# Expert routing moved into the aggregation, and eight static expert groups of 336 rows

### What does this kernel compute?

```python
# _L0_gnn_ref: out[row] += deg[row]^-0.5 * deg[col]^-0.5 * (LN(x) @ W.T + b)[col], then x = x + out
# _L0_ffn_ref, on LN(x):
logits = jnp.einsum('bsd,ed->bse', x, gate_w)
probs = jax.nn.softmax(logits, axis=-1)
topk_probs, topk_idx = jax.lax.top_k(probs, 2)
oh = jax.nn.one_hot(topk_idx, 8, dtype=x.dtype)
h = jax.nn.gelu(jnp.einsum('bsd,fed,bske->bskf', x, w1, oh) + jnp.take(b1, topk_idx, axis=0))   # 512 wide
y = jnp.einsum('bskf,def,bske->bskd', h, w2, oh) + jnp.take(b2, topk_idx, axis=0)               # 1024 wide
out = jnp.sum(y * topk_probs[..., None], axis=-2)
```

### What does the change do?

The routing is done tile by tile among the products of the aggregation. A tile's rows are scattered straight to their places in a buffer of 8 x 336 rows (rows beyond 336 of an expert go to a spare place). The buffer is filled with zeros first. The experts become eight static groups of three times 112 rows; the first layer has weights stationary and 336 rows moving, so that its output is already turned and the bias goes into the activation; the second bias is added as the result leaves. If an expert has more than 336 rows, the eight groups run again in further passes.

```diff
+UNIT = 112
+GROUP = 3 * UNIT
-        rows = nc.dram_tensor("rows", (NP, 2 * D), F16, kind="Internal").ap()
-        results = nc.dram_tensor("results", (ST * P, D), F32, kind="Internal").ap()
+        rows = nc.dram_tensor("rows", (NP, D), F32, kind="Internal").ap()
+        xs = nc.dram_tensor("xs", (8 * GROUP + 2 * NP, D), F32, kind="Internal").ap()
+        results = nc.dram_tensor("results", (8 * GROUP, D), F32, kind="Internal").ap()
...
# front, SyncE
+                        sp.wait_ge(blank, 1)
+                        for r in range(3):
+                            sp.dma_start(xs[7 * r * P:7 * (r + 1) * P, :].rearrange("(r p) d -> p r d", p=P),
+                                         m32.unsqueeze(1).to_broadcast([P, 7, D])).then_inc(filled, 16)
...
# front, GpSimd
+                        def send(j):
+                            pool.wait_ge(placed, j + 1)
+                            for i in range(2):
+                                pool.indirect_dma_start(xs[:, :], bass.IndirectOffsetOnAxis(ap=place_i[:, j, i:i + 1], axis=0),
+                                                        m16[:, j % MR, :, :].rearrange("p h d -> p (h d)").bitcast(F32), None).then_inc(sent[j % MR], 16)
+
+                        pool.wait_ge(filled, 48)
                         for j in range(NT):
                             root_of(pool, j, j, moments2, root2)
+                            if j >= 5:
+                                send(j - 5)
+                        for j in range(NT - 5, NT):
+                            send(j)
...
# front, TensorE: after the products of half h of tile n
+                                if (n, h) == (3, 1):
+                                    turn_rows(0)
+                                elif (n, h) == (4, 0):
+                                    turn_rows(1)
+                                    logits(0)
+                                elif (n, h) == (5, 0):
+                                    ranks(0)
+                                elif h:
+                                    turn_rows(n - 2)
+                                    logits(n - 3)
+                                    if n > 4:
+                                        ranks(n - 4)
...
# front, VectorE (choose: top two of the logits and a one-hot, 9 small operations;
# settle: rank, place and weight, 10 small operations)
+                        for i in range(4):
+                            expert_lo(i)
...
+                        for n in range(NT + 4):
+                            if n < NT:
+                                arrive(n)
+                            if 1 <= n <= NT:
+                                row_lo(n - 1)
+                            if 2 <= n < NT + 2:
+                                feature_lo(n - 2)
+                            if 3 <= n < NT + 3:
+                                choose(n - 3)
+                            if n >= 4:
+                                settle(n - 4)
...
# experts, GpSimd
+                        def rows_in(e, i):
+                            if e:
+                                pool.wait_ge(x_turned, 3 * e - 2 + i)
+                            pool.dma_start(g_row[0:UNIT, i, :].bitcast(F32), xs[e * GROUP + i * UNIT:e * GROUP + (i + 1) * UNIT, :]).then_inc(g_in[i], 16)
...
+                        def store(m):
+                            pool.wait_ge(y_out, m + 1)
+                            pool.dma_start(results[m * UNIT:(m + 1) * UNIT, :], y32[0:UNIT, m % 2, :]).then_inc(stored[m % 2], 16)
...
# experts, ScalarE
+                            act.activation(h32[:, m % 2, :], h_ps[m % 2], ACT.Gelu_apprx_tanh, bias=b1T[:, f, e:e + 1], scale=1 / (AS * WS)).then_inc(gelu_ok, 1)
...
# experts, TensorE
-                            pe.matmul(h_ps[:, :], chosen_rows(e), b1_rows[:, :], start=True, stop=False)
-                            for k in range(KD):
-                                for a, b in ((0, 0), (0, 1), (1, 0)):
-                                    mm = pe.matmul(h_ps[:, :], xT[:, a, k, :], w1s[:, k, b, :], start=False, stop=(k == KD - 1 and a == 1))
-                            mm.then_inc(h_ok, 1)
+                            for f in range(4):
+                                m = 4 * e + f
+                                if m >= 2:
+                                    pe.wait_ge(gelu_ok, m - 1)
+                                for k in range(KD):
+                                    for b, a in ((0, 0), (0, 1), (1, 0)):
+                                        mm = pe.matmul(h_ps[m % 2], w1s[:, k, b, f * P:(f + 1) * P], xT[:, e % 2, a, k, :],
+                                                       start=(k == 0 and a + b == 0), stop=(k == KD - 1 and b == 1))
+                                mm.then_inc(h_ok, 1)
...
+                        def work(q0):
+                            for i in range(3):
+                                turn(0, i)
+                            for e in range(8):
+                                first(e, q0)
+                                for i in range(3):
+                                    if e + 1 < 8:
+                                        turn(e + 1, i)
+                                    second(e, i, q0)
+
+                        work(4)
+                        passes = pe.value_load(passes_i[0:1, 0:1], min_val=1, max_val=4)
+                        with pe.If(1 < passes):
+                            with pe.Fori(1, passes) as p:
+                                pe.sem_inc(arrived, 1)
+                                pe.wait_ge(go, 1)
+                                pe.sem_inc(arrived, 1)
+                                work(0)
```

More of the change, by code:

```diff
@@ L21 @@
+import math
 from contextlib import ExitStack
@@ L43 @@
 RING = 5
+MR = 5
 CHP = CH + LEAST + 1
@@ L162, in front, with scratch @@
                 span_i = sb("span_i", [NT, 2], I32, c)
+                ring = more_hot.rearrange("p r n -> p (r n)")[:, 0:6144].bitcast(F32).rearrange("p (r n) -> p r n", r=3)
                 bias = sb("bias_l0", [P, D], F32, c)
+                gate16 = sb("gate16", [P, KD, 2, 8], F16, c)
+                which = sb("which", [P, 8], F32, c)
+                earlier = sb("earlier", [P, P], F16, c)
+                ones16 = sb("ones16_f", [P, P], F16, c)
+                alive = sb("alive", [P, 2], F32, c)
+                live, dead = alive[:, 0:1], alive[:, 1:2]
+                room = [27136]
+                def scratch(dt, *shape):
+                    n = math.prod(shape) * (1 if dt == F16 else 2)
+                    at, room[0] = room[0], room[0] + n
+                    flat_ = BIG[:, at:at + n] if dt == F16 else BIG[:, at:at + n].bitcast(dt)
+                    names_ = "abc"[:len(shape)]
+                    return flat_.rearrange(f"p ({' '.join(names_)}) -> p {' '.join(names_)}", **dict(zip(names_, shape)))
+                gate32 = scratch(F32, KD, 8)
+                logit, best, exps = (scratch(F32, NT, 8) for _ in range(3))
+                where = scratch(U32, NT, 8)
+                where_f, tops, spot, away = (scratch(F32, NT, 2) for _ in range(4))
+                neg, exp_sum = qmax, qscale
+                taken = scratch(F32, NT, 2, 8)
+                pair = scratch(F32, 2, 2, 8)
+                sel, total = (scratch(F16, NT, 8) for _ in range(2))
+                slot = scratch(F32, NT, 2)
+                most = scratch(F32, 1)
+                assert room[0] <= 28672, room
                 degs = BIG[:, 38656:38656 + 2 * NT * NT].bitcast(F32).rearrange("p (t j) -> p t j", t=NT)
@@ L456, in _ @@
                                 mm.then_inc(summed, 1)
-                            turn_rows(n - 3)
-                        for j in range(NT - 3, NT):
-                            turn_rows(j)
+                                if (n, h) == (3, 1):
[10 more added lines that the diff above has]
+                                        ranks(n - 4)
+                        turn_rows(NT - 2)
+                        logits(NT - 3)
+                        ranks(NT - 4)
+                        logits(NT - 2)
+                        ranks(NT - 3)
+                        turn_rows(NT - 1)
+                        logits(NT - 1)
+                        ranks(NT - 2)
+                        ranks(NT - 1)
+                        pe.wait_ge(ranks_out, NT)
+                        pe.matmul(counts_ps, ones16[:, :], total[:, NT - 1, :], start=True, stop=True).then_inc(counts_ok, 1)
                     @block.vector
@@ L661, in experts @@
[L661 to L670, removed]
@@ L686, in experts @@
[L686 to L691, removed]
-                W = [w_set(0), w_set(16384)]
-                next_w = BIG[:, 0:16384].rearrange("p (h k b f) -> p h k b f", h=2, k=KD, b=2)
-                stage = BIG[:, 50176:58368].bitcast(F32).rearrange("p (r n) -> p r n", r=4)
@@ new lines, in experts @@
+                g_row = sb("g_row", [P, 3, 2 * D], F16, c)
```

(221 more changed lines are left out.)

653 lines of the change are left out of this document (323 added, 330 removed).

### What did one profiled run look like?

How to read it: one execution, slowest core, us unless ns; L and a number is a source line. 1 busy time by engine, 2 the same in 40 slices (tenths; PEclk the granted TensorE clock), 3 DMA queues, 4 the chain that set the end, 5 groups by cost and what they waited for, 6 DMA issues and landing times. The chain is left out here.

```text
span 1400.2 us, 19245 instructions
## 1 busy us (share of the span) xinstructions
PE 1274.0 (91%) x7326; PEld 630.0 (45%) x7327; DVE 690.5 (49%) x1267; ACT 434.8 (31%) x535; POOL 189.0 (13%) x338
## 2 busy tenths in 40 slices
PE   4998999994299999999769999999999999999994
PEld 1444444453145555555334445555544444444441
DVE  8878785744654444444266523322134433534433
ACT  4233333434165445444145412232211201111111
POOL 1110110222011011110153200000000021121200
PEclk9999999996599999999979999999999999999996
DMA  8100012113275655555265311213013220100101
GB/s 335 31 16 28 31 31 73 45 61 109 75 246 205 210 207 187 192 193 181 87 230 175 110 61 49 73 65 117 30 61 98 83 76 0 60 31 31 61 16 41
DMA packets 47183, 140.42 MB, mean 100 GB/s; under 512 B 5515, under 2 KB 5771, under 8 KB 47041
## 3 DMA queue, kind: packets, MB, share of 16 engines
q1 hardware_dynamic: 35920, 97.94, 19.8%
q0 software_dynamic: 9744, 36.18, 7.9%
q10 hardware_dynamic: 1440, 5.24, 0.9%
HBM read 111.16 MB, written 31.86 MB: 102 GB/s over the span
## 5 line engine op out<-in xcount | busy, mean ns | idle before, releaser
L925 PE MATMUL h_ps<-BIG 128*128 128x512 f16 x576 | 129.6, 382 | 0.0
L939 PE MATMUL y_ps<-BIG 128*128 128x512 f16 x576 | 128.2, 379 | 0.0
L382 PE MATMUL ps_l<-BIG 128*128 128x512 f16 x480 | 114.2, 390 | 1.1 <-DVE BIG L480 1.1
L1421 PE MATMUL ps_t<-BIG 128*128 128x512 f16 x480 | 107.6, 385 | 1.2 <-issue 1.2
L1493 PE MATMUL ps_t<-BIG,X 128*128 128x512 f16 x480 | 105.2, 379 | 0.0
L1445 PE MATMUL ps_t<-BIG 128*128 128x512 f16 (+1 forms) x576 | 105.1, 344 | 0.0
L1463 PE MATMUL ps_t<-BIG,X 128*128 128x512 f16 x480 | 103.9, 379 | 0.0
L989 DVE SCALAR_TENSOR_TENSOR BIG<-BIG 128x1024 f16<-128x1024 f32 x72 | 85.5, 1223 | 27.4 <-ACT BIG L826 26.9
L424 PE MATMUL ps_l<-BIG 128*128 128x512 f16 x400 | 87.5, 379 | 0.8 <-DVE BIG L611 0.8
L1512 PE MATMUL ps_t<-BIG,B 128*128 128x512 f16 x400 | 88.0, 379 | 0.0
L1455 PE MATMUL ps_t<-B,X 128*128 128x512 f16 (+1 forms) x480 | 87.8, 344 | 0.0
(11 more groups left out here) (245 smaller groups left out, 1685.8 us busy)
## 6 DMA issues: line engine op xcount, KB each, us to landing
BIG<-w SPq DMA_DIRECT2D x64, 512.0 KB, 5.5
results<-BIG SPq DMA_DIRECT2D x24, 512.0 KB, 4.6
X<-x SPq DMA_DIRECT2D x18, 512.0 KB, 4.0
stage_t<-s SPq DMA_DIRECT2D x32, 256.0 KB, 3.2
rows<-BIG SPq DMA_DIRECT2D x10, 512.0 KB, 2.6
xres<-X ACTq DMA_DIRECT2D x10, 512.0 KB, 4.1
BIG<-xres SPq DMA_DIRECT2D x10, 512.0 KB, 3.4
out<-BIG SPq DMA_DIRECT2D x9, 512.0 KB, 2.6
```

Source lines behind the costliest of these rows:

```text
L382: mm = pe.matmul(h_ps[:, h, :], xT[:, j % 2, a, k, :], w[:, k, b, h * HALF:(h + 1) * HALF], start=bool(first and (j or i % 3 == 0)), stop= ...
L925: mm = pe.matmul(h_ps[:, :], xT[:, a, k, :], w1s[:, k, b, :], start=False, stop=(k == KD - 1 and a == 1))
L939: mm = pe.matmul(y_ps[:, h, :], hT[:, a, k, :], w2s[:, k, b, h * HALF:(h + 1) * HALF], start=False, stop=(k == 3 and a == 1))
L1421: mm = pe.matmul(ps[:, 4 + 2 * (j % 2) + h, :], XT[:, k, a, j * P:(j + 1) * P], halves[:, h, k, b, :], start=(k == 0 and a + b == 0), stop ...
```

### What were the times without the change?

| | |
|---|---|
| median of 3 | 1402.54 us (1402.08 to 1404.8) |
| profiled execution | 1401.89 us |
| its span | 1400.2 us |
| TensorE matmul busy | 1274.0 us, 91% |
| TensorE weight loads | 630.0 us, 45% |
| VectorE | 690.5 us, 49% |
| ScalarE | 434.8 us, 31% |
| GpSimd | 189.0 us, 13% |
| DMA | 140.42 MB, 100 GB/s over the span |

### Faster or slower?

Run time went down by 2.7%.

The changed kernel takes 1363.91 us (median of 4, 1363.48 to 1367.7) against 1403.17 us before (1402.08 to 1404.8): a ratio of 0.9725, 95% interval 0.971 to 0.974. The profiled execution spans 1362.4 us against 1400.2.

A forecast was written before the change was run, and what follows sets the result against it. The prediction took the kernel as bound by TensorE nearly everywhere, except in the routing between aggregation and experts. Its sum was 1402.5 - 17 (gap) + 5 (aggregation) - 46 (experts) + 4 (waits) = 1348 us, range 1325 to 1376.

The forecast's parts named there:

- the aggregation: Aggregation stage: the routing's small VectorE operations, 4 us a tile, just fit behind a tile's products, with perhaps 5 us lost.
- the gap: Between aggregation and experts: most logits, ranks and places are hidden behind products, 59 us falls to 42, 17 us back.
- the experts: Expert stage, where TensorE never waits as long as loads keep up: 46 us less.
- waits at the groups' starts: Experts: rows come in and results leave by GpSimd's queue, so 4 us of the gain is taken back.
- the turned first layer: Experts' first layer: 768 products of 336 columns take 111 us against 129.6, 18 us less.
- the bias products: Experts: three a tile, 72 at 0.22 us, go, 16 us less.
- the turns of the hidden rows: Experts: these turns go, 14 us less.
- the row turns: Experts: claimed to change little, with no size given.
- The price of 0.43 ns a column in every shape: TensorE's products in the experts: columns cost 0.43 ns in every shape, making 258,048 first-layer columns 111 us.
- The way to slower: Experts: one has over 336 rows, a second pass of about 265 us makes about 1690 us; chance 9%.
- The zero fill: Filling the row buffer (11 MB) runs under the counting, where DMA is idle; no cost in the sum.

### Why was the prediction nearly right, and where it failed?

The prediction was 1348 us in a range of 1325 to 1376; the kernel took 1363.9. The direction and the main cause were right; one term, the aggregation, was mis-sized by 12.6 us of a miss of 15.9. The others partly cancel: the gap came out 5.6 us worse and the stages left out of the sum 4.6 us worse, the experts 6.6 us better. Without that luck the time would have been some 1370 us, still inside the range.

The main cause of the outcome is TensorE's work in the experts. That stage fell from 301.8 to 253.2 us, 48.6 us, against 39 us for the whole kernel. TensorE is busy in 253.16 of the 253.2 us, so what counts is how many columns move through it: 336 rows per expert instead of 384, no bias products, no turns of the hidden rows. Together these are 109,824 columns, 47 us at 0.43 ns each. With 72 products of 512 columns put back, as many as the biases had needed, the kernel took 1381.7 us, 17.8 more, of which 14.5 lie in the experts.

Point by point:

- The experts, predicted at 46 us less, with 4 of them lost to waits at the groups' starts: 48.6 us less were measured, and the loss did not appear. That 46 came so near is in part luck. Its three parts, 18 us for the turned first layer, 16 for the bias products and 14 for the turns of the hidden rows, add up to 48. The first layer gave 16.3 us; the hidden turns are 10.6 us by columns, not 14; the row turns, taken as little changed, give 5 us by columns. And TensorE, said never to wait there, had idled 3.6 us that also went.
- The price of 0.43 ns a column in every shape held for 336 columns too: 768 products took 113.3 us, 111 were forecast. The Trainium skill, "TensorE: Matmul & The Clock Gate", section "Back-to-back issue gap", gives an isolated product's spacing at full clock as columns / 2.4 + 2.5 ns, an estimate of 142.5 ns for 336, and says that a sustained stream comes below it at 512 columns (131 ns). The trace agrees with the formula, also in a stream, and not with the 131 ns: 78 products of 336 columns in 11.28 us, the last of them 0.31 us long, are 142.5 ns from start to start, and 24 of 512 in 5.34 us, the last 0.38 us long, are 215.7 ns.
- The routing gap, predicted to fall by 17 us to 42: it fell by 11.4 us, from 64.1 to 52.7, counted from the last aggregated product. The parts were named, their sizes were too small. 26 us go to the last tiles, 17 to scatter, barrier and reload, 9 to three row turns where one was enough before. In the 26 us TensorE waits 10.9 us in one piece for a feature copy on ScalarE. With the scatter issued early 7.0 of them remain, because ScalarE does that copy only behind the last tile's norm; what another order would give was not tested.
- The step that failed: that the small operations of the routing just fit behind a tile's products, with perhaps 5 us lost. The aggregation grew by 17.6 us, from 91.4 to 109.0. VectorE did have the room that the prediction counted (71.9 us of work in 109). What was not counted is an order: a tile's rows wait in one of five buffers until they are scattered, ScalarE may not write the next tile there before that, and GpSimd issued the scatter behind the next tile's root (its part of the norm) instead of in its idle time ahead of it. ScalarE waited 19.6 us in five waits for it, and TensorE behind some of them. With this one order turned round the kernel took 1353.7 us, 10.3 less: the aggregation 102.3 us, the gap 49.2. That is two thirds of the miss.
- The rest of the aggregation's growth: TensorE idles 4.7 us ahead of the fourth tile. VectorE splits the first expert's weights there, into the two float16 parts, which was done in the experts before, and for 2.4 of the 4.7 us it waits by way of ScalarE for a weight load. Moving the splits behind the first tiles brought nothing measurable (1363.5 us): an idle of 3.85 us came up ahead of a turn. The routing's own products and one more row turn inside the stage are some 3 us by the timeline. Twice the granted clock fell to 0.83 in a window of 10 us, and 40 products took 10.3 us instead of 8.8; with the scatter issued early the second of these is gone. Apart from the moved splits none of this was tested by itself.
- The end of the experts was taken as unchanged and grew by 3.7 us. The last result is now stored by GpSimd's queue, and from that store's issue to the first instruction behind the barrier it takes 10.3 us (648.1 to 658.4) where SyncE's took 5.9 (689.4 to 695.2). The read of the number of passes stands in the same stretch; what of the 4.4 us belongs to which was not tried.
- The way to slower, a second pass for an expert with over 336 rows, did not come: there are 768 products of the first layer, eight groups once.
- The zero fill, taken as free, cost 0.7 us at most: the aggregation begins at 231.3 us against 230.6.

Altogether the move of the routing cost 6.2 us as it was made (155.5 to 161.7 us from first aggregated to first expert product), and would have brought 4.0 with the scatter issued early (151.5).

### What carries over to other kernels?

When work is hidden behind a busy engine, it is not enough that the helper engines have the time in sum: follow each buffer round its ring, and ask at which place in which engine's order it is given back. A transfer that frees a buffer belongs ahead of the next thing that its issuing engine has to wait for; here that was worth 10.3 us. And where TensorE is busy in all of a stage, count its columns: padding, bias products and turns that can be folded into another engine's instruction come off nearly one for one.

### What did the runs show of the hardware that was not expected?

- Loading 112 stationary columns takes longer than loading 128: 130 ns against 99 in the same stage, yet the 576 products that follow took 128.0 us, as before with 128 (128.2). Two groups of the kernel after and, last, the second layer's loads of the kernel before:

```profile
L1124 PEld LDWEIGHTS ps_e<-BIG 128*112 128x112 f16 x576 | 73.2, 130 | 45.8
L1109 PEld LDWEIGHTS ps_e<-BIG 128*128 128x128 f16 x768 | 75.6, 99 | 38.7 <-issue 2.3
L939 PEld LDWEIGHTS y_ps<-BIG 128*128 128x128 f16 x576 | 56.3, 98 | 68.0
```

  The Trainium skill, "TensorE: Matmul & The Clock Gate", section "Weight-path perf modes — Fast Weight Load (FWL) and DoubleRow", says that the fast load is used only for a full 128 columns; the trace agrees with that. Under products of 512 columns the load stays hidden.
- One idle of 4.7 us inside a dense stage was followed by a granted clock of 0.83, the mean of its window (260 to 270 us), and 40 products there took 10.33 us where 40 at full clock took 8.79. The same came behind an idle of 2.24 us (10.31 us, 0.83 from 330 to 340 us), yet not behind one of 2.40 us (8.79 us, 1.00 from 300 to 310 us), so the length of the idle alone does not tell. In the run with the splits moved, 250 to 270 us stayed at 1.00 and the dip came in the window of the new idle (270 to 280, 0.83). Products of the kernel after, behind the idles of 4.7, 2.40 and 2.24 us:

```profile
262.05 10.33 PE L536 MATMUL ps_l<-BIG 128*128 128x512 f16 x40 [4.73 <-DVE X L776]
...
307.95 8.79 PE L536 MATMUL ps_l<-BIG 128*128 128x512 f16 x40
...
330.33 10.31 PE L536 MATMUL ps_l<-BIG 128*128 128x512 f16 x40
```
